# A new order of steps per engine and a new choice of PSUM banks in a six-deep image pipeline

**Profiler page.** The page is one execution under the profiler, slowest core; times in us unless marked ns, Lnnn a source line. Parts: engine busy times, 40 slices in busy tenths (PEclk is TensorE's granted clock), DMA queues, the critical chain, the costliest instruction groups (busy, mean ns, idle before and its releaser), DMA issues.

```text
span 5077.1 us, 161499 instructions
## 1 busy us (share of the span) xinstructions
PE 4411.5 (87%) x56844; PEld 3459.9 (68%) x56844; DVE 3305.1 (65%) x10973; ACT 3557.9 (70%) x7155; POOL 2312.4 (46%) x5717
## 2 busy tenths in 40 slices
PE   4799999999998998998998999999999998769980
PEld 3567767776776776776776776777677776559980
DVE  3477767776776776776776776777677776433335
ACT  3688878887887887887887887888788887422220
POOL 2244444444544444444544444445444444335550
PEclk7899999999999999999999999999999999779995
DMA  5001111111111112111111111111111110038874
GB/s 92 1 14 26 26 27 26 25 26 27 23 22 24 26 26 27 26 25 27 23 23 24 26 26 27 26 25 26 23 22 24 26 26 7 7 96 243 227 202 141
DMA packets 265504, 227.09 MB, mean 45 GB/s; under 512 B 28957, under 2 KB 243872, under 8 KB 264448
## 3 DMA queue, kind: packets, MB, share of 16 engines
q1 hardware_dynamic: 220016, 174.42, 19.4%
q0 software_dynamic: 19200, 26.22, 1.8%
q10 hardware_dynamic: 25488, 16.05, 1.1%
HBM read 174.37 MB, written 43.31 MB: 43 GB/s over the span
## 4 chain that ended last, share of the span: by engine, by line
PE 34%; issue 27%; ACT 15%; POOL 13%; DVE 7%; DMA 1%; SPq 1%; POOLq 1%; ACTq 0%; DVEq 0%
PE psum L675 10%; PE psum L642 6%; POOL sorted_x L1127 4%; ACT prob L914 4%; PE psum L711 4%; PE psum L666 4%; POOL token_y L1182 3%; PE psum L569 3%; DVE neg_max L1265 3%; POOL rstd L1058 2%; ACT yn L871 2%; ACT qk L898 2%; PE psum L637 2%; ACT L914 2%; ACT L921 1%
## 5 line engine op out<-in xcount | busy, mean ns | idle before, releaser
L1265 DVE TENSOR_REDUCE neg_max<-psum 69x4 fp32r<-69x788 f32 (+2 forms) x1280 | 1169.7, 942 | 416.6 <-PE psum L642 397.2
L914 ACT ACTIVATE prob<-psum 128x788 f32<-128x788 f32 (+2 forms) x1280 | 933.4, 775 | 272.0 <-PE psum L666 269.7
L1053 POOL TENSOR_TENSOR ve<-mv,eps 128x2 f32<-128x2 f32 x704 | 137.4, 195 | 1425.3 <-DVE mv L1250 1423.8
L666 PE MATMUL psum<-qk 32*128 32x197 f32 (+2 forms) x10240 | 587.2, 345 | 182.0 <-ACT prob L914 93.4
L642 PE MATMUL psum<-qk 32*128 32x197 f32 (+1 forms) x10240 | 588.7, 344 | 79.9 <-ACT qk L898 36.4
L871 ACT ACTIVATE yn<-h,nbias,rstd 128x128 f32<-128x128 f32 (+1 forms) x1280 | 547.1, 489 | 138.3 <-POOL nbias L1068 137.9
L666 PEld LDWEIGHTS psum<-qk 32*128 32x128 f32 (+1 forms) x10240 | 382.0, 166 | 345.1 <-issue 92.8
L1058 POOL TENSOR_TENSOR rstd<-ve,mhalf 128x2 f32<-128x2 f32 x832 | 581.0, 698 | 55.4
L1280 DVE RECIPROCAL yT<-psum 128x197 f32<-128x197 f32 x320 | 444.9, 1390 | 197.9 <-PE psum L675 197.9
L642 PEld LDWEIGHTS psum<-qk 32*128 32x128 f32 (+1 forms) x10240 | 382.2, 163 | 227.0 <-issue 66.5
L675 PE MATMUL psum<-prob,vpad 69*32 69x197 f32 (+2 forms) x10240 | 485.3, 327 | 7.1 <-issue 6.5
(11 more groups left out here) (215 smaller groups left out, 8761.6 us busy)
## 6 DMA issues: line engine op xcount, KB each, us to landing
prob<-w SPq DMA_DIRECT2D x221, 256.0 KB, 3.1
prob<-x SPq DMA_DIRECT2D x192, 196.0 KB, 5.9
prob<-x SPq DMA_DIRECT2D x192, 189.0 KB, 7.0
prob<-sorted_x SPq DMA_DIRECT2D x112, 130.0 KB, 2.2
kept<-h SPq DMA_DIRECT2D x64, 128.0 KB, 6.5
prob<-token_y SPq DMA_DIRECT2D x64, 128.0 KB
prob<-kept ACTq DMA_DIRECT2D x36, 128.0 KB
prob<-token_y SPq DMA_DIRECT2D x64, 69.0 KB
```

Of the source, the lines that this page charges most:

```text
L666: last = mm(strip_bank(name, l, j)[0:m, a, first:NTOK], qk[s][strip, 1, a, t0:t0 + m], qk[s][strip, 0, a, first:NTOK], start=True, stop=True)
L914: run(prob_of(s, t)[0:m, 4 * half:4 * half + 4, first:NTOK], heads_in(f"scores{t}", l, half)[0:m, :, first:NTOK], ACT.Exp, scale=SCALE).th ...
L1265: v.tensor_reduce(neg_max[s][0:m, t, first:first + 2 * STRIP].rearrange("p (j a x) -> p j a x", a=2, x=HD)[:, :, :, 0], heads_in(f"rows{t} ...
```

**Starting point.**

| what | us |
|---|---|
| median of 3 executions | 5078.18 (5075.86 to 5079.89) |
| the profiled execution | 5078.83 |
| its span in the profile | 5077.1 |
| TensorE matmuls busy in the span | 4411.5 (87%) |
| ScalarE busy | 3557.9 (70%) |
| VectorE busy | 3305.1 (65%) |
| GpSimd busy | 2312.4 (46%) |

**Computes.**

```python
h = concat([cls, patches @ conv_w + conv_b]) + pos_embed     # 64 x 197 x 128
for i in range(4):
    q, k, v = split(layernorm(h) @ qkv_w[i] + qkv_b[i])      # 8 heads of 16
    h = h + softmax(q @ k.T * 0.25) @ v @ proj_w[i] + proj_b[i]
    h = h + gelu(layernorm(h) @ fc1_w[i] + fc1_b[i]) @ fc2_w[i] + fc2_b[i]
h = layernorm(h)
h = h + retention(layernorm(h))                 # scores * decay ** distance, no softmax
x = layernorm(h)
a = x + mha_rope(rmsnorm(x))                    # causal softmax attention
h = h + a + moe(rmsnorm(a))                     # 8 experts of width 512, top 2
```

**Patch.** The four order strings and the string of banks are replaced; tables of steps, the steps themselves and all else stay.

```diff
-TENSOR_ORDER = ("51412413231234313145353421352150150322355315411144143145345331031135000113403143043")
-VECTOR_ORDER = ("151444443333321212111553553444533301114400553335555141114554515354355553454543151305051411"
+TENSOR_ORDER = ("12353121231541245432154124333453352152321253014035445432130131251102012321031223210")
+VECTOR_ORDER = ("411251244522233355511411122244433335534445555011100445555553523253535225351211155122323220"
                 "0")
-SCALAR_ORDER = ("0052112112544533334212121455355302314124114431534503330511141000443333")
-GPSIMD_ORDER = ("24215454442224211111204444333344551141144430003333555104444445111")
-
-TENSOR_BANKS = ("6 1 0 3 0 1 40 24 4 62 06 1 4 6 7 7 4 2 0 5 2 46 24 2 20 24 5 3 5 5 0 4 2 4 4 7 24 26 5 62 04 6 1 5 "
-                "0 2 5 1 6 3 1 46 06 7 62 60 0 1 4 0 7 0 4 3 1 0 0 0 6 4 7 3 20 24 6 20 26 1 3 1 7 7 2")
+SCALAR_ORDER = ("0334031141124324432554333552121422134354035314012405111003223224310111")
+GPSIMD_ORDER = ("34444443444422232333125121212215444144455052111140000143333353222")
+
+TENSOR_BANKS = ("6 6 1 2 4 3 04 60 5 24 02 2 3 3 1 7 4 0 2 0 2 60 26 5 60 26 4 1 1 7 7 6 3 3 6 5 26 64 5 04 60 5 2 5 "
+                "5 0 6 5 5 0 3 02 46 1 02 02 1 4 3 2 4 4 1 1 0 2 2 2 7 7 6 4 26 64 3 40 46 0 2 4 4 0 3")
```

**Estimate beforehand.** TensorE was taken to bound the pipelined stage. Halving the scores' wait gains 75 to 85 us, table loads and short gaps take back about a third, so 50 us saved: 5,028 us, range 4,925 to 5,115.

**Effect.** Change in run time: -1.1%.

| what | before | after |
|---|---|---|
| median, us | 5079.03 | 5021.51 (5017.93 to 5022.84) |
| ratio to before, with its 95% interval | | 0.9886 (0.9869 to 0.9903) |
| span of the profiled execution, us | 5077.1 | 5020.8 |
| TensorE matmuls busy, us | 4411.5 | 4412.7 |
| ScalarE busy, us | 3557.9 | 3740.0 |

The kernel is 57.5 us faster. TensorE has the same work, so the whole of the gain is idle time: span less busy time was 665.6 us and is 608.1 us.

The account below looks back on a forecast made before the run.

Parts of the forecast that it names:

- What bounds the stage: Pipelined stage: TensorE is the limit, busy 917.7 us of 1000; an order changes only its idle time, 82 us per 1000.
- The scores' wait halves: TensorE's wait ahead of the scores (L666), 37.3 us per 1000, falls by 18 to 20, or 75 to 85 us.
- The others little: TensorE's other waits, among them row scores 15.6 and transposes 7.8 us per 1000, were to change little.
- Two more table loads take back a third: ScalarE: eight loads a step for six, 2 x 1.283 us more, take back about a third of the gain.
- Short gaps between scores1 and sums: Three scores1-to-sums gaps on TensorE are only about 2 us, while two exponentials take 2 x 0.775.
- The strongest way to a slower kernel: Both added loads land in short gaps: TensorE waits 165 us more against 80 gained, 5,163 us; chance of slower 0.29.
- Fill and drain, at the same depth, stay: Start and end of the image pipeline: at the same depth, their time was to stay unchanged.

**Why the prediction came out right, and which of its steps did not.**

The forecast was 5,028 us and the kernel took 5021.5. The range and the direction were right, but that the sum came so close is luck: it looked for the whole gain, 50 us, in the steady step of the pipeline, and this gave 23 of the 57 us. The other 34 came from turns of the loop and from fill and drain, which it had put at nothing.

**What bounds the stage: right.** The forecast said that TensorE is the limit and that an order can only change its idle time. Matmul time stayed (4411.5 and 4412.7 us); idle time fell by 57.5 us, as much as the kernel's time.

**The scores' wait halves: right in kind, a little too large.** TensorE's wait ahead of the scores, the matmuls whose exponentials ScalarE takes, was to fall by 18 to 20 us per 1000. It fell from 37.3 to 22.9, by 14.4: the waits for VectorE, 16.6, are gone, but those for exponentials only went from 19.0 to 15.2. That such a wait is worth its time was shown: in the old order scores0 and scores1 of one image stand back to back, and with the exponential between them cut to half its columns the wait fell by 0.32 us a step and the old kernel by 21 us.

**"The others little": wrong, and the largest miss in the step.** All waits but those of the scores were to change little. The new order has a back-to-back pair of its own, which the forecast left out, since it looked at scores only and not over the end of a pass (one walk over the order strings): rows0 of layer 0 ends a pass and rows1 of the same image begins the next. These are the two parts of the row scores, from which VectorE takes maxima. Each fills four of the eight PSUM banks, rows1 takes two that rows0 has just filled, and TensorE waits 1.10 us there in every step. In ordinary steps, with the turns left out, the waits ahead of the scores fall by 0.98 us, those ahead of the row scores rise by 1.17, and all others together fall by 0.65. With the two readers that hold the banks of rows1, a maximum and an exponential, shortened by about 0.4 us, the wait fell by 0.41 us a step and the kernel by 26 us, so it is on the path.

**Two more table loads take back a third: right in size, in kind only in part.** A load changes the function table of ScalarE, and the new order has eight a step for six. With gelu replaced by the identity, and so no loads at all, the old order fell to 5028.6 us and the new to 4944.2, so the gap between them grew from 57 to 84 us: the new order's loads cost 27 us more than the old one's, about a third of 84. A load of 1.283 us costs the step 0.125 us in the old order and 0.156 in the new. By these prices two more loads make some 0.3 us of the 0.5 us a step by which the new order's loads cost more; the rest is that all of them cost more, which the forecast did not have. Most of a load falls into ScalarE's idle time: without loads this grows from 142 to 279 us per 1000 in the new order. The Trainium skill, "ScalarE: Activation LUTs", section "What ACT_TABLE_LOAD costs", gives the same 1283 ns for the load and adds a drain of about 1380 ns for every switch to a different set. Here the trace agrees with the load and shows no such drain. In ScalarE's timeline of the new kernel gelu ends at 2141.66 us, and the exponential starts 1.31 us later with the load between:

```profile
2140.92 0.74 ACT L921 ACTIVATE work<-psum,tw 128x197 f32<-128x197 f32 x2
2141.68 1.28 ACT L914 ACT_TABLE_LOAD   x1
2142.97 0.83 ACT L914 ACTIVATE prob<-psum 128x788 f32<-128x788 f32 x1
```

**Short gaps between scores1 and sums: did not come about.** The sums are the matmuls that read the exponentials. With only some 2 us between them and scores1 they were to wait for a table load; in the steady 1000 us of the new kernel no matmul of the sums waits for an exponential, and their weight loads wait 2.2 us in all. The strongest way to a slower kernel rested on this.

**"Fill and drain, at the same depth, stay": wrong, and the turns of the loop were left out of the sum.** A turn, the jump back to the start of the loop after every six passes, cost 9.23 us in the old kernel and costs 6.97 in the new, eight times: 18 us. With six of the eight turns taken away the old order took 5029.1 us and the new 4987.6, so the gap shrank from 57 to 41.5 us. The fill takes 6.8 us more and the drain 23.3 less, together 16.5 less. That part is read from the traces alone; its cause was not tested.

So the measured outcome has no single cause. TensorE does the same work with less idle time, and of the 57 us some 23 come from the step, some 18 from cheaper turns of the loop and some 16 from fill and drain. The step's part, 0.39 us in each of 58 full passes, is what was left of a larger gain after a new wait for PSUM banks and two more table loads.

**What to carry to other kernels.**

Read an order as a ring, over the end of a pass, and look for every pair of steps whose second takes PSUM banks that the first has just filled, not for the kind that waits today. Price a software pipeline in three parts, by the spacing of an instruction that runs once per step: the ordinary step, the turn of the loop, and fill with drain; an order moves all three. Place the loop's turn where the bounding engine waits anyway.

**What the runs showed of the hardware that was not expected.**

A turn of the loop cost 9.23 us with code for six images in its body, while the same code laid out straight cost 0.2 us more a step than the loop's ordinary steps. Nearly half of the turn is a clock loss: after the 4.63 us gap TensorE ran at a granted clock of 0.50 for about 10 us, which by its 76 matmuls there, against 648 in the 51 us before the gap, costs an estimated 4 us. Those 51 us hold ordinary waits of up to 1.28 us, and the clock stood at 1.00. Table loads, though they are 10.3 us of a 65 us step on ScalarE in the new kernel, cost only 1.25 us of it.
